# Two one-row bias products from two row groups, back to back

### What is the reference?

```python
def attn(xn):                        # per batch element: 2048 tokens, 1024 features
    ...                              # latent attention, 8 heads, softmax over 2048 keys
    return o @ W_O + b_O             # b_O: 1024 values, added to every token
def ffn(xn):
    ...                              # 8 experts, Sinkhorn gates, the two best experts of a token
    return xn + expert_out
x = x + attn(layernorm(x)) + ffn(layernorm(x))
```

### What was edited?

The two halves of `c0` stand on partitions 0 and 32. In `out_proj` the four 128-row products of a tile come first, and then both one-row products, each from the row group where its half stands. The load of `b_O` becomes two loads, so the waits for the loads of that queue count four instead of three. The same is done in the fallback path, which these inputs don't enter.

```diff
-("c0", [1, D], BF16)
+("c0", [33, 512], BF16)
...
-            g.dma_start(out=S["c0"], in_=dw["bo"].rearrange("(o d) -> o d", o=1)).then_inc(m["qk"], 16)
+            for dh in range(2):
+                g.dma_start(out=S["c0"][32 * dh:32 * dh + 1, :],
+                            in_=dw["bo"][dh * 512:(dh + 1) * 512].rearrange("(o d) -> o d", o=1)).then_inc(m["qk"], 16)
...
             def prep_transposes():
-                t.wait_ge(m["qk"], 3 * 16)
+                t.wait_ge(m["qk"], 4 * 16)
...
                 for dh in range(2):
-                    o = bank(2 * k + dh)
                     for gg in range(2):
-                        t.matmul(o, S["un"][:, gg, i * 128:(i + 1) * 128], S["wpr"][:, gg, dh * 512:(dh + 1) * 512],
-                                 start=(gg == 0), stop=False)
-                    mm = t.matmul(o, S["onesb"][0:1, :], S["c0"][:, dh * 512:(dh + 1) * 512], start=False, stop=True)
-                mm.then_inc(m["t_y"], 1)
+                        t.matmul(bank(2 * k + dh), S["un"][:, gg, i * 128:(i + 1) * 128],
+                                 S["wpr"][:, gg, dh * 512:(dh + 1) * 512], start=(gg == 0), stop=False)
+                bias_rows(2 * k, "t_y")
+
+            def bias_rows(b, sem):
+
+                for dh in range(2):
+                    mm = t.matmul(bank(b + dh), S["onesb"][32 * dh:32 * dh + 1, :], S["c0"][32 * dh:32 * dh + 1, :],
+                                  start=False, stop=True)
+                mm.then_inc(m[sem], 1)
...
                     for dh in range(2):
-                        v.tensor_tensor(S["c0"][:, dh * 512:(dh + 1) * 512], bank(2 * k + dh)[0:1, :],
-                                        S["c0"][:, dh * 512:(dh + 1) * 512], ALU.add).then_inc(m["v_pre"], 1)
+                        c0 = S["c0"][32 * dh:32 * dh + 1, :]
+                        v.tensor_tensor(c0, bank(2 * k + dh)[0:1, :], c0, ALU.add).then_inc(m["v_pre"], 1)
```

More of the change, by code:

```diff
@@ L242, in build_nc @@
             ("P96", [128, T], BF16), ("kk2", [128, T], BF16), ("ckt", [128, NT, 32], BF16),
-            ("Gt", [128, 8, 64], BF16), ("gcst", [128, 8], BF16), ("wpr", [128, 2, D], BF16), ("c0", [1, D], BF16),
+            ("Gt", [128, 8, 64], BF16), ("gcst", [128, 8], BF16), ("wpr", [128, 2, D], BF16), ("c0", [33, 512], BF16),
             ("qt", [128, 2, 2, 512], BF16), ("Eb", [128, 4, 1024], BF16),
@@ L964, in _ @@
                     for dh in range(2):
-                        o = bank(4 + dh)
                         for gg in range(2):
[L967 to L970, removed]
+                            t.matmul(bank(4 + dh), S["un"][:, gg, i * 128:(i + 1) * 128],
+                                     S["wpr"][:, gg, dh * 512:(dh + 1) * 512], start=(gg == 0), stop=False)
+                    bias_rows(4, "r_ty")
                     t.wait_ge(m["r_vy"], i + 1)
@@ L1286, in weights @@
                 else:
-                    v.wait_ge(m["qk"], 3 * 16)
+                    v.wait_ge(m["qk"], 4 * 16)
                     for dh in range(2):
-                        v.tensor_tensor(S["c0"][:, dh * 512:(dh + 1) * 512], bank(2 * k + dh)[0:1, :],
-                                        S["c0"][:, dh * 512:(dh + 1) * 512], ALU.add).then_inc(m["v_pre"], 1)
+                        c0 = S["c0"][32 * dh:32 * dh + 1, :]
+                        v.tensor_tensor(c0, bank(2 * k + dh)[0:1, :], c0, ALU.add).then_inc(m["v_pre"], 1)
             evac_q(0, WHERE[("Q", 0)])
```

### What did one profiled run look like?

One profiled execution on the slowest core, in us unless ns is written; L12 is line 12 of the kernel. 1 busy time (PEld: TensorE's weight loads), 2 busy tenths in 40 slices (PEclk: granted clock), 3 DMA queues, 4 the chain that ended last, 5 costly groups with the idle time before them and its releaser, 6 DMA issues.

```text
span 1069.2 us, 16841 instructions; the slowest of 8 cores (1055.8 to 1069.2 us)
## 1 busy us (share of the span) xinstructions
PE 995.1 (93%) x6283; PEld 409.9 (38%) x6283; DVE 348.2 (33%) x554; ACT 381.5 (36%) x472; POOL 220.0 (21%) x244
## 2 busy tenths in 40 slices
PE   5677679959999999999999999999999999999996
PEld 2332233424333443344333443344334433344442
DVE  5943611306121341125221611153212511162221
ACT  3757825100435215530545035512453055401110
POOL 4420410311311131212211231122021132111111
PEclk7999879979999999999999999999999999999999
DMA  9699798999799879967999979977999899698821
GB/s 260 193 248 233 119 183 151 136 200 175 166 238 153 167 178 185 163 128 184 189 224 186 149 169 189 176 112 184 211 195 181 172 154 190 129 192 171 206 75 61
DMA packets 79127, 186.38 MB, mean 174 GB/s; under 512 B 7583, under 2 KB 7839, under 8 KB 79007
## 3 DMA queue, kind: packets, MB, share of 16 engines
q0 software_dynamic: 65024, 146.72, 76.6%
q1 hardware_dynamic: 14016, 38.50, 11.2%
HBM read 250.44 MB, written 38.86 MB: 271 GB/s over the span
## 4 chain that ended last, share of the span: by engine, by line
PE 81%; DMA 11%; SPq 3%; DVE 1%; POOL 1%; issue 1%; ACT 0%; POOLq 0%; DVEq 0%; ACTq 0%
PE psum L805 41%; PE psum L838 21%; DMA y<-s_ring 6%; PE psum L688 5%; PE psum L702 5%; DMA s_ring<-wexp 3%; PE psum L815 2%; PE psum L795 2%; SPq L344 2%; PE psum L713 2%; PE psum L853 1%; SPq L345 1%; DMA s_moe<-xn_rows,s_lst 1%; DVE s_yg L1224 1%; PE psum L715 1%
## 5 line engine op out<-in xcount | busy, mean ns | idle before, releaser
L805 PE MATMUL psum<-s_xT,s_ring 128*128 128x512 bf16 x2048 | 462.7, 380 | 0.8 <-DVE s_xT L1307 0.8
L1487 ACT ACTIVATE s_Eb<-psum 128x1024 bf16<-128x1024 f32 x256 | 248.3, 1025 | 162.5 <-PE psum L690 162.5
L805 PEld LDWEIGHTS psum<-s_xT,s_ring 128*128 128x128 bf16 x2048 | 192.2, 98 | 261.3 <-issue 45.0
L838 PE MATMUL psum<-s_ring,s_moe 128*128 128x512 bf16 x1024 | 231.8, 384 | 11.5 <-DMA s_ring<-wexp 11.5
L1353 DVE TENSOR_TENSOR s_moe<-s_rl,psum 128x512 bf16<-128x512 bf16 x128 | 88.0, 688 | 438.1 <-PE psum L805 438.1
L1527 ACT ACTIVATE s_rl<-psum 128x512 bf16<-128x512 f32 x128 | 76.5, 597 | 345.3 <-PE psum L805 345.2
L838 PEld LDWEIGHTS psum<-s_ring,s_moe 128*128 128x128 bf16 x1024 | 98.3, 99 | 134.3 <-issue 23.6
L688 PE MATMUL psum<-s_qt,s_P 64*128 64x512 bf16 x256 | 80.9, 388 | 2.4 <-ACT s_cs L1505 1.6
L690 PE MATMUL psum<-s_qt,s_kk 64*128 64x512 bf16 x256 | 81.1, 389 | 0.0
L411 POOL DMA_DIRECT2D s_ring<-wg x32 | 25.4, 800 | 254.0 <-PE psum L815 227.9
L455 POOL DMA_INDIRECT y<-s_yg,s_lsts x32 | 31.7, 990 | 206.6 <-DVE s_yg L1224 206.6
(11 more groups left out here) (187 smaller groups left out, 609.2 us busy)
## 6 DMA issues: line engine op xcount, KB each, us to landing
s_ring<-wg POOLq DMA_DIRECT2D x32, 1024.0 KB, 19.4
s_ring<-wp POOLq DMA_DIRECT2D x32, 1024.0 KB, 28.7
s_ring<-wexp POOLq DMA_DIRECT2D x32, 1024.0 KB, 26.3
s_ring<-x SPq DMA_DIRECT2D x16, 512.0 KB, 13.1
y<-s_ring SPq DMA_DIRECT2D x16, 512.0 KB, 18.1
s_yg<-y SPq DMA_DIRECT2D x16, 512.0 KB, 14.7
y<-s_yg SPq DMA_DIRECT2D x16, 512.0 KB, 9.3
xn_rows<-s_moe SPq DMA_DIRECT2D x16, 256.0 KB, 19.0
```

The source lines that it names most:

```text
L805: mm = t.matmul(bank(2 * k + i), wt[:, c % 4, (ft % 8) * 128:(ft % 8 + 1) * 128], S["xT"][:, c, 0:TC], start=(c == 0), stop=(c == 7))
L838: mm = t.matmul(pb[:, (2 * k + dh) * 512:(2 * k + dh + 1) * 512], hT[:, f, j * 128:(j + 1) * 128], wt[:, f % 4, dh * 512:(dh + 1) * 512], ...
L1487: s.activation(out=S["Eb"][:, n2 % 4, :], in_=slot(WHERE[("S", n2)]), func=AF.Exp, scale=SC).then_inc(m["s_ex"], 1)
```

### What were the times without the change?

| what | value |
| --- | --- |
| time, median of 3 runs (lowest) | 1073.08 us (1072.05) |
| profiled execution: its own time, span | 1070.74 us, 1069.2 us |
| TensorE busy | 995.1 us, 93% of the span |
| chain that ended last | PE 81%, DMA 11% |
| longest waits of TensorE | 20.8 us in all for ScalarE's normalised tiles, 11.5 us for expert weights |
| core with the shortest span | 1055.8 us, mean granted clock 0.978 |
| core with the longest span | 1069.2 us, mean granted clock 0.969 |

### What did the forecast say?

The prediction took TensorE to bound the kernel where the change acts. From 1072.5 us it took off 7.0 us for 16 tiles, gave back 0.5 us for expert-weight waits, and forecast 1066 us, range 1062.5 to 1070.5.

### Did it help?

Run time went down by 0.72%.

The kernel with the change takes 1063.93 us (median of 6 runs), the kernel before 1072.57 us (median of 6). Runs disturbed by a lower clock on one die are left out of the ratio, which is 0.9928, with a 95% interval from 0.9914 to 0.9941. On 1072.57 us that is 7.7 us less, from 6.3 to 9.2 us. The profiled execution of the new kernel took 1063.66 us, its slowest core 1062.1 us.

The account below looks back on a forecast made before the run.

Parts of the forecast that it names:

- TensorE as the bound: Between 560 and 700 us matmuls cover 139.51 of 140 us; shortening TensorE's program there should shorten the span nearly one for one.
- The switch at 0.11 us: In out_proj, each switch between row groups costs about 0.11 us; four per tile become two, saving 0.22 us.
- The overlap: In out_proj, the second one-row product of a pair adds 0.00 us, saving 0.21 us per tile; otherwise total gain about 3.5 us.
- A loss to waits for expert weights: With DMA engines at 0.91 between 560 and 700 us, waits for expert weights take back 0.5 us of the gain.
- The forecast gain of the tiles: A tile of out_proj takes 1.28 instead of 1.72 us, saving 0.44 us; on 16 tiles 7.0 us.
- The granted clock: A shifted start lowering the slowest core's clock by 0.007 would add 10 us, giving 1076 us; about 1.5 us per 0.001.

### Why was the prediction right?

**The main cause.** The kernel is 7.7 us faster (ratio 0.9928, 0.9914 to 0.9941) because a tile of 128 tokens takes 1.29 us of TensorE's program in the output projection instead of 1.72 us. About half of it is two switches between 128-row and one-row products fewer per tile, the other half is that the second one-row product runs beside the first. With the one-row products moved behind the four 128-row products, but both still read from partition 0, the kernel was 3.7 us faster than the kernel before (ratio 0.9965), and the stretch from the first to the last 128-row product of the projection shrank from 694.7 to 691.1 us; with the second row group as well it is 687.9 us. With the halves of the bias on partitions 0 and 32 and the old order, nothing changed: ratio 1.0009 (0.9995 to 1.0023), stretch 694.7 us.

**TensorE as the bound: right.** The prediction took TensorE's program as the bound around the tiles and passed its saving on nearly one for one. Between 300 and 980 us its matmuls cover 677.04 us of 680 before and 677.02 after, at a granted clock of 1.00. The stretch shrank by 6.8 us; 16 tiles at 0.43 us are 6.9 us. A kernel that leaves the bias products out shrank the stretch by 13.1 us; by the steps of the chain of waits it is 16 x 0.86 = 13.8 us, less 0.43 us for the end of the last tile, which lies outside. Its device time fell by 12.0 us (10.3 to 13.7). So about twice the saving came through as well.

**The switch at 0.11 us: right.** The prediction put a switch between row groups at 0.11 us, from two steps: 0.32 us for a one-row product, and 0.54 us for the two 128-row products behind it, where 0.21 us is the step of a 512-column product behind its own kind. It is the change between 128 rows and one row that costs this, and not every change of row group: the second one-row product is read from another row group than the first, and adds 0.00 us. With the bias held in a tile of 128 rows, 127 of them zero, the steps fell to 0.22 and 0.43 us, though each bias product then worked on 128 rows. The Trainium skill says something close: its page "TensorEngine Tiling (Array Packing)", section "Key Properties", states that a change of the tiling mode drains TensorE, while different tiles work independently. The traces here agree with the first part as far as a price goes, 0.11 us for each change. They also show that behind a change the weight load of the next product starts together with that product, and 0.21 us ahead of it where all products use 128 rows; the load takes 0.09 us. That this makes the price was not shown by itself.

**The overlap: right.** The prediction carried the step of 0.00 us over from the attention scores, 64-row products from two row groups, to one-row products from partitions 0 and 32. The pair adds 0.32 us from two row groups and 0.53 us from one. That agrees with the second part of what the Trainium skill states there, that different tiles work independently; here the two products write different PSUM banks, and no run tried one bank.

**A loss to waits for expert weights: wrong.** The prediction took 0.5 us off the gain for it, since the DMA engines were busy for 0.91 of the time between 560 and 700 us. No wait of TensorE for a transfer of expert weights shows between 300 and 1000 us on any core, before, after, or without the bias products. The two such waits of the slowest core lie ahead of the tiles (11.5 us in all before, 12.3 us after). So a high share of busy DMA engines was no sign that the weights came late.

**The time.** 1066 us was forecast and 1063.93 us measured. The forecast gain of the tiles, 7.0 us, was right to 0.2 us against the trace's 6.8 us. Of the 2.1 us that are left, 0.5 us are the waits that did not come; the other 1.6 us no run explains, but they are less than the 2.9 us of the ratio's interval, and the ratio's gain of 6.3 to 9.2 us holds 7.0 us. The granted clock, named as the way to a slower time, did not move that way: the slowest core's mean was 0.969 before and 0.970 after. Its price, 1.5 us for each 0.001, was read from the two outermost cores of one execution and does not hold in general: with the change a core at 0.968 had a span of 1058.4 us, and one at 0.970 had 1062.1 us.

### What carries over to other kernels?

A one-row product between products over 128 rows costs two switches besides its columns; here these were about 0.22 us beside 0.21 us of columns. Collect such products so that one switch in and one out serve several of them, and put their operands in different row groups, with different PSUM banks, so that they run side by side. The order alone gave half of the gain, the row groups alone none. If the operands can't be moved, filling up to 128 rows with zeros took the same time in the trace (1.30 against 1.29 us for a tile).

### What was not expected of the hardware?

The cores of one execution differ by up to 13.4 us in span (1055.8 to 1069.2 us before), but not in the stretch from the first to the last product of the projection: 694.6 to 694.7 us on all eight. The difference is made before it: the stretch begins at 285.9 us on the fastest core and at 299.1 us on the slowest. What sets the slowest core apart happens in the first 300 us, where the granted clock of the eight cores was 0.87 to 0.91 in the first 230 us and 0.92 to 1.00 from there to 300 us; from 300 to 1000 us it was 1.00 on all. How much of the late start is the clock's doing no run shows. For a change inside the stretch, its length in one trace is therefore a sharper measure than the device time: the eight cores agreed within 0.1 us before and 0.2 us with the change, where the ratio's interval was 2.9 us wide.
